# One of 64 row blocks of the first gather fetched by SyncE with plain transfers, in loops of four turns

**Profile.** The page is one execution under the profiler, slowest core; times in us unless marked ns, Lnnn a source line. Parts: engine busy times, 40 slices in busy tenths (PEclk is TensorE's granted clock), DMA queues, the critical chain, the costliest instruction groups (busy, mean ns, idle before and its releaser), DMA issues. The chain is left out here.

```text
span 5134.5 us, 87736 instructions
## 1 busy us (share of the span) xinstructions
PE 4113.3 (80%) x24996; PEld 3765.1 (73%) x24997; DVE 2643.0 (51%) x9389; ACT 846.1 (16%) x2617; POOL 3474.6 (68%) x3768
## 2 busy tenths in 40 slices
PE   0477777777777777759989898899888998689998
PEld 0476776767766667658888888888888887568887
DVE  7433333333333333345676666666666765554444
ACT  2001000010000000001222222222222221241111
POOL 0577777777777777757777777777777777235554
PEclk9867777777777777658999999999999998599999
DMA  7444444444444444434455545555555455322222
GB/s 212 134 116 119 117 118 118 119 118 118 118 119 118 118 118 119 115 84 118 138 148 148 152 145 146 145 153 146 146 150 150 144 146 152 99 68 76 73 73 69
DMA packets 361208, 639.48 MB, mean 125 GB/s; under 512 B 105581, under 2 KB 230381, under 8 KB 360989
## 3 DMA queue, kind: packets, MB, share of 16 engines
q0 software_dynamic: 171840, 469.16, 32.2%
q1 hardware_dynamic: 181621, 155.12, 9.9%
q10 hardware_dynamic: 7632, 13.77, 0.7%
HBM read 548.73 MB, written 89.00 MB: 124 GB/s over the span
## 5 line engine op out<-in xcount | busy, mean ns | idle before, releaser
L403 PEld LDWEIGHTS sums<-sel,rows 128*128 128x128 f32 x13312 | 1939.0, 227 | 782.7 <-DMA rows<-xn,idx 414.2
L403 PE MATMUL sums<-sel,rows 128*128 128x64 f32 x13312 | 1944.8, 310 | 688.9 <-DMA rows<-xn,idx 312.1
L460 POOL DMA_INDIRECT rows<-xn,idx x1664 | 1577.9, 948 | 644.8 <-issue 634.1
L460 POOL DMA_INDIRECT rows<-h,idx x1664 | 1585.7, 953 | 578.8 <-issue 527.1
L411 DVE TENSOR_SCALAR sel<-cols,rel_now,wgt_now 128x64 f32<-128x64 f32 x3360 | 781.8, 338 | 7.8
L417 DVE TENSOR_TENSOR agg<-agg,sums 128x128 f32 x832 | 240.6, 289 | 786.0 <-issue 570.0
L612 DVE TENSOR_TENSOR pre<-z,b_g 128x256 f32<-128x256 f32 x98 | 41.6, 425 | 558.2 <-PE z L607 558.2
L1816 PE MATMUL e_hidden_ps<-tokens_t,w 128*128 128x256 f32 x1248 | 277.9, 381 | 0.9 <-ACT tokens_t L1840 0.9
L1828 PE MATMUL y_ps<-w,e_hidden 128*128 128x256 f32 x1248 | 277.0, 380 | 0.0
L987 PE MATMUL hidden_ps<-xt,w 128*128 128x128 f32 x1568 | 250.1, 282 | 21.2 <-ACT msg_t L1108 21.0
L1816 PEld LDWEIGHTS e_hidden_ps<-tokens_t,w 128*128 128x128 f32 x1248 | 238.5, 191 | 34.1 <-ACT tokens_t L1840 1.3
(11 more groups left out here) (227 smaller groups left out, 4701.9 us busy)
## 6 DMA issues: line engine op xcount, KB each, us to landing
rows<-xn,idx POOLq DMA_INDIRECT x1664
rows<-h,idx POOLq DMA_INDIRECT x1664
w<-in_ffn_w SPq DMA_DIRECT2D x16, 1024.0 KB, 7.8
ln_rows<-in_x SPq DMA_DIRECT2D x52, 256.0 KB
xn<-ln_normed ACTq DMA_DIRECT2D x52, 256.0 KB, 4.4
kv_tile<-xn SPq DMA_DIRECT2D x98, 128.0 KB, 2.2
h<-h_rows SPq DMA_DIRECT2D x98, 128.0 KB, 2.1
tile<-xn SPq DMA_DIRECT2D x98, 128.0 KB
```

What stands on the lines that cost most here:

```text
L403: last = nc.tensor.matmul(sums[:, g, h, :], rows[:, u, k, h * P:(h + 1) * P], sel[:, u, k, :], start=(c == 0), stop=(c == GROUP - 1))
L460: nc.gpsimd.indirect_dma_start(out=rows[:, u, k, :], out_offset=None, in_=source, in_offset=bass.IndirectOffsetOnAxis(ap=idx[:, u, k:k + 1 ...
```

**Timings so far.**

- time, median of 3 runs: 5138.18 us (5135.38 to 5139.31)
- span of the profiled execution: 5134.5 us
- busy: TensorE: 4113.3 us (80%)
- busy: TensorE weight load: 3765.1 us (73%)
- busy: GpSimd: 3474.6 us (68%)
- busy: VectorE: 2643.0 us (51%)
- busy: ScalarE: 846.1 us (16%)
- indirect transfers of the first gather (rows<-xn,idx): x1664, 1577.9 us busy, mean 948 ns
- stretch of the first gather: about 150 to 2260 us

**Reference program.**

```python
def _gcn_layer(x, W, b, edge_weight, edge_src, edge_dst):
    support = x @ W
    msgs = support[edge_src] * edge_weight[:, None]
    agg = jax.ops.segment_sum(msgs, edge_dst, num_segments=N_NODES)
    return agg + b
...
xn = _layernorm(x, axis=-1)
x = x + _L0_gnn_ref(xn, L0_gnn_W1, L0_gnn_b1, L0_gnn_W2, L0_gnn_b2, edge_weight, src, dst) + _L0_mix_ref(xn[None], ...)[0]
x = x + _L0_ffn_ref(_layernorm(x, axis=-1)[None], ...)[0]
```

**Patch.** In the first gather the last block of every fourth turn is no longer fetched by GpSimd. SyncE fetches its 128 rows with 128 plain transfers of one row, 32 in each turn of four: it loads the indices of the block into partition 0, reads four of them at a time into registers, and issues four transfers with them as row numbers. The rows go to a buffer of their own, `lent`; TensorE uses it for that block, waits for its four parts before its last group of the turn, and signals when it is free again. SyncE waits for that signal in the second turn of each four. A new input, `in_src_lent`, holds the indices. All engines' loops, in both gathers, now have a body of four turns instead of two; the second gather fetches as before.

```diff
+QUAD = 4
+QUADS = TURNS // QUAD
+LENT = P // QUAD
...
 LOG_WIN = 6
...
+def by_quads(engine, first, end, body):
+
+    with engine.Fori(first, end) as n:
+        for q in range(QUAD):
+            body(n, q)
+
+
+def turn_by_turn(engine, body, peeled, first=0):
+
+    assert 2 * peeled % QUAD == 0
+    for t in range(first, 2 * peeled):
+        body(t // QUAD, t % QUAD)
+    by_quads(engine, 2 * peeled // QUAD, QUADS - 2 * LATE // QUAD, body)
+    for t in range(TURNS - 2 * LATE, TURNS):
+        body(t // QUAD, t % QUAD)
+
+
+def pair_of(n, q):
+
+    return 2 * n + q // 2, q % 2

...
-        def window_products(g, u, before):
+        lends = layer in LENT_LAYERS
+        if lends:
+            lent = sb("lent", [P, D])
+            lent_idx = sb("lent_idx", [1, P], I32)
+            lent_idx_loaded = [sem(f"lent_idx_loaded{p}_") for p in range(QUAD)]
+            lent_loaded = [sem(f"lent_loaded{p}_") for p in range(QUAD)]
+            lent_used = sem("lent_used")
+
+        def load_lent_indices(sp, n, part):
+            one = slice(n, n + 1) if isinstance(n, int) else bass.ds(n, 1)
+            sp.dma_start(lent_idx[:, part * LENT:(part + 1) * LENT],
+                         m.in_src_lent[one, part * LENT:(part + 1) * LENT]).then_inc(lent_idx_loaded[part], 16)
+
+        def lend(sp, n, q):
+
+            n, part = (n, q - 1) if q else (n - 1, QUAD - 1)
+            wait_apart(sp, lent_idx_loaded[part], 16 * n + 16, m.sp_passed)
+            if part == 0 and not (isinstance(n, int) and n == 0):
+                wait_apart(sp, lent_used, n, m.sp_passed)
+            for r in range(part * LENT, (part + 1) * LENT, 4):
+                at = load_values(nc, mybir.EngineType.SP, lent_idx[0:1, r:r + 4], N - 1)
+                for j in range(4):
+                    sp.dma_start(lent[r + j:r + j + 1, :], source[bass.ds(at[j], 1), :]).then_inc(lent_loaded[part], 16)
+            load_lent_indices(sp, n + 1, part)
+
+        def landed(n, q, with_this):
+
+            whole, (i, u) = 16 * GROUP * SUB, pair_of(n, q)
+            if not lends or u == 0:
+                return whole * (i + with_this)
+            lacks = 16 * (with_this and q == QUAD - 1)
+            return (2 * whole - 16) * n + (whole * (q // 2 + with_this) - lacks)
+
+        def window_products(g, u, before, lent_last=False):

             for h in range(KD):
                 for c in range(GROUP):
                     k = g * GROUP + c
-                    last = nc.tensor.matmul(sums[:, g, h, :], rows[:, u, k, h * P:(h + 1) * P], sel[:, u, k, :],
+                    of = lent[:, h * P:(h + 1) * P] if lent_last and k == SLOTS - 1 else rows[:, u, k, h * P:(h + 1) * P]
+                    last = nc.tensor.matmul(sums[:, g, h, :], of, sel[:, u, k, :],
                                             start=(c == 0), stop=(c == GROUP - 1))
                     if h == 0 and c == 0 and before is not None:
                         last.then_inc(before, 1)
...
-                def turn(i, u):
-                    sp.wait_ge(rows_loaded[u][BANKS - 1], 16 * GROUP * SUB * i)
+                def turn(n, q):
+                    i, u = pair_of(n, q)
+                    sp.wait_ge(rows_loaded[u][BANKS - 1], landed(n, q, False))
                     sp.dma_start(idx[:, u, :], m.in_src[bass.ds(2 * i + u, 1)].rearrange("o p c -> (o p) c")
                                  ).then_inc(idx_loaded[u], 16)
                     if has_tile(i, u):
                         mix.free(sp, i - 1, u)
                         mix.load(sp, 2 * i + u, u)
+                    if lends:
+                        lend(sp, n, q)
                     if has_tile(i - 1, u):
                         mix.store(sp, i - 1, u)
                     dense.sp(sp, i - 1, u)

-                for i in range(1, dense.peeled):
-                    for u in range(2):
-                        turn(i, u)
-                with sp.Fori(dense.peeled, loops - LATE) as i:
-                    for u in range(2):
-                        turn(i, u)
-                for i in range(loops - LATE, loops):
-                    for u in range(2):
-                        turn(i, u)
+                if lends:
+                    for part in range(QUAD):
+                        load_lent_indices(sp, 0, part)
+                    lend(sp, 0, 1)
+                turn_by_turn(sp, turn, dense.peeled, 2)
+                if lends:
+                    lend(sp, QUADS, 0)
+                    for part in range(QUAD):
+                        sp.wait_ge(lent_idx_loaded[part], 16 * QUADS + 16)
                 for u in range(2):
                     dense.sp(sp, loops - 1, u)
                 dense.sp_end(sp)

             @block.gpsimd
             def _(pool):
-                with pool.Fori(0, loops) as i:
-                    for u in range(2):
-                        pool.wait_ge(idx_loaded[u], 16 * i + 16)
-
-                        wait_apart(pool, rows_used[u], i + 1, m.pool_passed)
-                        for k in range(SLOTS):
-                            nc.gpsimd.indirect_dma_start(
-                                out=rows[:, u, k, :], out_offset=None, in_=source,
-                                in_offset=bass.IndirectOffsetOnAxis(ap=idx[:, u, k:k + 1], axis=0)
-                            ).then_inc(rows_loaded[u][k // (GROUP * SUB)], 16)
+                def turn(n, q):
+                    i, u = pair_of(n, q)
+                    pool.wait_ge(idx_loaded[u], 16 * i + 16)
+
+                    wait_apart(pool, rows_used[u], i + 1, m.pool_passed)
+                    for k in range(SLOTS - 1 if lends and q == QUAD - 1 else SLOTS):
+                        nc.gpsimd.indirect_dma_start(
+                            out=rows[:, u, k, :], out_offset=None, in_=source,
+                            in_offset=bass.IndirectOffsetOnAxis(ap=idx[:, u, k:k + 1], axis=0)
+                        ).then_inc(rows_loaded[u][k // (GROUP * SUB)], 16)
+
+                by_quads(pool, 0, QUADS, turn)

...
@@ -517,7 +570,7 @@
                     dve.sem_inc(turn_added, 1)
                     mix.dve(dve, i, u, 3)

-                two_by_two(dve, loops, turn, dense.peeled)
+                turn_by_turn(dve, turn, dense.peeled)
                 mix.dve_end(dve)
                 dense.dve_end(dve)

...
-                def turn(i, u):
+                def turn(n, q):
+                    i, u = pair_of(n, q)
                     t = 2 * i + u
+                    takes_lent = lends and q == QUAD - 1
                     first, end = load_values(nc, mybir.EngineType.PE, m.table[0:1, bass.ds(t, 1), TURN:TURN + 2], NP)
                     mix.pe(pe, i, u, 0)
                     if not before_first(i, u, 1):
@@ -553,8 +609,12 @@
                     wait_apart(pe, sel_ready, t + 1, m.pe_passed)
                     for g in range(TURN):
                         if g % SUB == 0:
-                            pe.wait_ge(rows_loaded[u][g // SUB], 16 * GROUP * SUB * (i + 1))
-                        last = window_products(g, u, rows_used[1 - u] if g == 0 else None)
+                            whole = 16 * GROUP * SUB * (i + 1)
+                            pe.wait_ge(rows_loaded[u][g // SUB], landed(n, q, True) if g // SUB == BANKS - 1 else whole)
+                        if takes_lent and g == TURN - 1:
+                            for part in range(QUAD):
+                                pe.wait_ge(lent_loaded[part], 16 * LENT * (n + 1))
+                        last = window_products(g, u, rows_used[1 - u] if g == 0 else None, takes_lent)
                         if g < TURN - 1:
...
@@ -564,11 +624,16 @@
                         with pe.Fori(first, end) as w:
                             pe.wait_ge(further_sel, w + 1)
                             for g in range(TURN):
-                                last = window_products(g, u, None)
+                                last = window_products(g, u, None, takes_lent)
                             last.then_inc(further_sum, 1)
+                            if takes_lent:
+                                pe.wait_ge(further_sum, w + 1)
+                    if takes_lent:
+                        pe.wait_ge(summed, t + 1)
+                        pe.sem_inc(lent_used, 1)
                     mix.pe(pe, i, u, TURN)

-                two_by_two(pe, loops, turn, dense.peeled)
+                turn_by_turn(pe, turn, dense.peeled)
                 mix.pe_end(pe)
                 dense.pe_end(pe)
         mix.after()
...
+        "src_lent": padded(padded(src, NCH * P).reshape(QUADS, QUAD, SLOTS, P)[:, QUAD - 1, SLOTS - 1, :], QUADS + 1),
         "dst": columns(dst_padded),
         "dst_rows": dst_padded.reshape(TURNS, SLOTS * P),
```

More of the change, by code:

```diff
@@ L53 @@
 LATE = (TURNS - UNITS) // 2 + 1
+QUAD = 4
+QUADS = TURNS // QUAD
+LENT = P // QUAD
+LENT_LAYERS = (1,)
 TABLES = "natural_log_exp_and_others"
@@ L59 @@
```

(17 more changed lines are left out.)

**Effect.** Run time went up by 22.8%.

The changed kernel took 6309.91 us (median of 4 runs, 6306.26 to 6316.22), the kernel before 5138.75 us beside it. The ratio is 1.2277, with an interval of 1.2259 to 1.2294: 1171 us slower. The forecast had the direction and missed the size by far: it was 338 us slower, and the measured time lies above its range of 5100 to 5700 us.

A forecast was written before the change was run, and what follows sets the result against it. SyncE was to become the first gather's bound: 13.8 + 7.2 + 1.5 = 22.5 us a turn, with the wait 93 us per four turns instead of 80; 13 us times 26 is 338 us more, 5476 us, range 5100 to 5700.

The forecast's parts named there:

- GpSimd sets the pace of the first gather: First gather before the change: GpSimd's issue of indirect transfers, 1.25 us apart, sixteen a turn, makes a turn 20.0 us.
- a block not fetched gives back 1.25 us: First gather: one of 64 indirect transfers less gives back 1.25 us in four turns, 26 times: 32 us, if SyncE keeps up.
- SyncE can't keep up: First gather: SyncE needs 22.5 us a turn against about 19.7 us, so four turns take 93 us instead of 80.
- the price of a transfer: SyncE in the first gather: one-row transfers are issued 0.43 us apart, so 32 take 13.8 us a turn.
- The wait for the lent buffer: SyncE, second turn of each four: it waits about 3 us until PE and VectorE have used the lent buffer.
- The price of a value read into a register: SyncE in the first gather: reading a value from SBUF costs an estimated 0.22 us, 7.2 us for 32 a turn.
- the rest of SyncE's turn: SyncE in the first gather: the index, tile and store issues take 1.5 us a turn.
- Double loops bring nothing: Loop bodies of four turns instead of two, both gathers: no effect visible in the rows, no time put on it.
- The way to the other side: First gather: transfer and value together under 0.55 us, GpSimd stays the bound, 5107 us; chance of faster 0.40.

**Why the prediction had the direction and missed the size.**

The change made the kernel 1171 us slower, 6310 instead of 5139 us, where 338 us more were forecast. The main cause is that SyncE became the bound of the first gather. With 32 one-row transfers and eight reads of four register values it needs 29.4 us for a turn that GpSimd does in about 20 us; the first gather went from 2093 to 3118 us, 1025 of the 1171 us. With the reads cut from eight a turn to one, and the transfers kept, the first gather took 2061 us. With the reads kept and the transfers cut to a quarter it took 2125 us.

**That GpSimd sets the pace of the first gather, and that a block not fetched gives back 1.25 us, was right.** With one read a turn the first gather was 32 us shorter than before (2060.8 against 2092.7 us), which is 26 x 1.25. With the second gather's loops put back to two turns as well, the whole kernel took 5103 us, 31 us less than before.

**That SyncE can't keep up was right**, and so was the price of a transfer: 0.43 us was put, 0.41 us measured. The wait for the lent buffer was put at 3 us in four turns and is 2.5 us.

**The price of a value read into a register was the step that failed.** The prediction put 0.22 us; the trace has 1.70 us for a read of four, 0.42 us a value. For the 128 values of four turns the difference of 0.2 us is 26 us, 26 times: about 680 us, as much as the 687 us by which the first gather lay over its forecast (1025 against 338). The smaller errors nearly cancel: the rest of SyncE's turn (below) was put too low, the transfers and the wait a little too high, and the unrolled turns at the two ends of the gather, at about 28 us, are shorter than those in the loop. The sum of the forecast has a slip of its own: 32 x 0.22 is 7.0 us and not 7.2, and without it the forecast would have been about 17 us lower still. The prediction had its own bound at hand, the 3.47 us in which VectorE reads six values, and took less than half of that quotient, although nothing in the rows spoke for a discount. And the kernel before reads values on TensorE and VectorE, and its trace has the durations. This is the answer for line 92, the helper that reads them, in the kernel before, from the queues of the two sequencers:

```profile
L92 PEldq FUSED_REGOPS  x500: 60/151/165, 157.6 to 4397.7; - x167
L92 PEldq SEQ_ASSERT  x416: 18/18/26, 157.8 to 4397.9; - x139
L92 DVEq TENSOR_LOAD <-table x416: 353/536/1729, 188.3 to 4422.2; - x139
L92 PEldq TENSOR_LOAD <-table x208: 532/540/723, 156.8 to 4396.9; - x104
```

A load of 0.54 us and 0.15 + 0.02 us for each value make 1.22 us for four before anything between the instructions is counted, so 0.30 us a value is the least that the rows allow. With that the turn comes to 13.8 + 9.8 + 1.5 = 25.1 us, and four turns with the wait to 103 us; with the quotient of VectorE (0.5 us a value) the turn comes to 31 us. The measured 29.4 us lies between, and the forecast of 22.5 us below both. The Trainium skill ("DMA: Bandwidth & Descriptors", section on latency and other measured facts) gives about 600 ns as the floor of such a load; SyncE's loads of four values took 457 to 737 ns here, median 552 ns, so the trace agrees in size but goes below that floor, and the measurement decides.

**The rest of SyncE's turn was put at 1.5 us and is 2.7 us.** The index load of the lent block, the waits with their increments and the loop were left out. That is 1.2 us x 104 = 125 us. Inside the loop 2.4 us come on top once in four turns, where SyncE's loop begins anew, some 50 us in 20 gaps; what they wait for was not tested.

**"Double loops bring nothing" was wrong, and the loops were not in the sum.** They cost 122 us in the second gather, where nothing else changed. With nothing lent and the loops of four turns kept, the kernel took 5247 us, 113 us more than before, and with only the second gather put back to loops of two turns the changed kernel took 6193 us instead of 6310 us. In the loops of two turns of the second gather the queues that carry instructions do not appear between 2700 and 4200 us; in those of four turns they carry 273 packets there (154 and 119), and TensorE stands about once an iteration for 4.6 us with nothing to wait for but its issue. Behind such a standstill its granted clock was lower: 0.53 in the 5 us behind one of them, and 0.90 over the second gather as a whole, against 0.93 in the kernel before. With nothing lent, TensorE's products (13620 on record, 13621 before) took 64 us longer in sum, and TensorE was idle 47 us longer: 111 us together. The Trainium skill ("Runtime: NRT & Kernel Launch", section on instruction fetch mechanics) says that a taken branch to a page outside the window that is held forces a fetch before execution goes on; the trace agrees, as TensorE's long stalls come about once in each iteration and only in the kernels in which both instruction queues carry packets there. No trace shows the fetched page itself. The first gather shows no such cost as long as GpSimd sets its pace: with nothing lent and loops of four turns it took 2093.5 us, as before. Between 600 and 2000 us one of the two instruction queues carries 104 packets there and the other, q8, none; which engine's queue q8 is was not settled. At which body size the second gather's loop stops fitting wasn't tried.

**The way to the other side** needed a transfer and a value together under 0.55 us; they take 0.83 us. It was given a chance of 0.40, far too much for what the rows of the kernel before said: at least 0.38 us of transfer and at least 0.30 us of value give 21.8 us for 32, over the 19.7 us of GpSimd already.

Of the 27 us between the gathers no experiment was made for its own sake; they vanish with the reads (32.2 us with one read a turn). That fits the trace, where SyncE issues the last lent rows at 3301.0 us, 34 us after GpSimd's last transfer at 3267.1.

**What to carry to other kernels.**

When work is moved to an idle engine, price each piece in the sequencer's own time and multiply by its count before asking about bandwidth: here 32 rows cost 27 us a turn on SyncE although the transfers carried 32 KB. The address of a data-dependent transfer can cost as much as its issue (0.42 against 0.41 us), and the trace of the kernel before has rows for both, issues that follow each other and the line of the helper that reads values. A change in the unrolling of a shared loop is a change of its own: look at the instruction queues and the granted clock in the stretch of the loop, and keep it out of the stages that gain nothing from it.

**What was not expected of the hardware.**

A read of four values into registers takes 1.70 us on SyncE, of which the load is 0.55 us; reading eight at a time saved only 0.45 us for each load left out, as a load of eight takes 0.78 us. A one-row transfer with a register address is issued in 0.225 us and the next follows 0.41 us later, 0.33 us where the same four addresses are used again. And 26 times 128 one-row transfers beside GpSimd's indirect ones left their pace at 1.25 us: with one read a turn GpSimd waited for indices 0.9 us in 1600 us. One standstill of TensorE, 4.8 us long, was followed by a granted clock of 0.53 for 5 us.
